# The general-case flag summed on GpSimd rather than on TensorE, with two steps of the front moved, in a one-core layer-norm, autocorrelation and LoRA FFN kernel

## The chip, the cores and the metric

The kernel runs on one core of a Trainium2 chip. The core has five instruction streams that run side by side: TensorE (PE, matmuls), VectorE (DVE), ScalarE (ACT), GpSimd (POOL) and SyncE (SP, which here issues the DMAs). They meet only at semaphores. The metric is the device time of one execution, in microseconds; less is better.

## What is computed

The input `x` is 2 x 2048 tokens of 1024 numbers. In short:

```python
xn = (x - mean(x)) / sqrt(var(x) + 1e-5)               # per token
def qlora(x, wq, A, B):                                # wq is tiled 4 times along its input axis
    return x @ tile(wq, (1, 4)).T + x @ A.T @ B.T * 0.5
g = silu(qlora(silu(qlora(xn, w1q, a1, b1)) * qlora(xn, w3q, a3, b3), w2q, a2, b2))
f = rfft(xn); corr = irfft(f * conj(f))                # autocorrelation of each token
w, delay = top_k(corr, 6)                              # softmax(w) weighs six rotations of xn
s = sum(rotate(xn, delay) * softmax(w))
out = x + s * g
```

The softmax gives all its weight to lag 0 where the peak at lag 0 stands high enough above the others, and then `s` is `xn`. The kernel computes for each token a bound on that gap, and runs the exact, long path (`general`) for a group of tokens only if some token in it fails the test. With these inputs no token fails.

## The kernel before, in words

The 4096 tokens are taken in 8 groups `i` of 512, each of 4 tiles `q` of 128 tokens. The hidden axis of 2752 is taken in 22 pairs `p` (`gb` and `ub` hold the gate and the up half), since each weight matrix repeats four times and only a quarter of its input axis is stored.

Every engine has a stream written out by hand. The streams of group `i` also do the front of group `i+1`, in slots named by the number of the pair:

- PE: `up(i, p)` runs the chains of pair `p`: 12 matmuls, six into each bank. On odd pairs `lora` first adds the low-rank part of two pairs, in four 32-row matmuls. `z2` multiplies the products of four pairs by `a2` into the bank `zb`, in 6-column matmuls. `odd_power` and `lags` compute the autocorrelation bound in the bank `mb`, which `flag_sum` and `z_across` use too. After pair 21 the `down` matmuls of four tiles follow, and among them the last two `z2`.
- ACT: for each pair `gate` (silu); in the slots 2, 8, 14 and 20 (`NORM_AT`) it normalises the four tiles of the next group. In group 0 only three of the four stand there and `normalise(1, 3)` comes behind the tail. ACT also copies the down banks out (`gg`).
- DVE: for each pair `product`, then sums of products; in the slots 1, 7, 13, 19 the statistics of the next group's tiles; in `Z_AT` their projections on the rows of `a1` and `a3` (`project`). Behind the tail come the four projections of tile 3 (`last_projections`), then the flag (`some`), a branch on it, and the final multiply and add.
- POOL: for each tile `spread` (from variance to scale and shift), `differences` and `sums` (the folded inputs of the matmuls). In group 0 it also computes five `w2_low` ahead of tile 3's spread. [...]

The flag goes this way: in slot 16 DVE writes `rest`, for each partition the number of failing tiles. PE sums it over the partitions by a matmul with a matrix of ones behind pair 18 (`flag_sum`, into `mb`), and DVE reads `mb` at the end of the group. `z_across` of the next group waits until that has been read.

A stream is in order, so what stands behind a waiting instruction on its engine waits too. `gate(21)` stands behind slot 20's `normalise`; the last `z2` waits for the product of pair 21; `spread(i+1, 3)` stands behind `sums(i+1, 2)`.

## Time and profile before

| | us |
|---|---|
| median of 3 runs (906.37 to 908.01) | 906.62 |
| the profiled execution, its own time | 906.62 |
| its span, from the first instruction to the last | 904.8 |
| PE busy | 845.1 (93%) |
| DVE busy | 648.2 (72%) |
| POOL busy | 308.1 (34%) |
| ACT busy | 299.1 (33%) |
| mean granted TensorE clock | 0.976 of full |

Groups 1 to 7 start at 181.4, 283.9, 386.5 us and so on, one each 102.5 us. The span runs from the first instruction to the last; the time has 1.8 us more around it. In a timeline row the columns are start, length, engine, line, operation, written tile and read tiles, the sizes, how many instructions were merged, and in brackets how long the engine sat idle before and what released it. A matmul's row is longer than its slot on PE, since matmuls are pipelined: the step between starts is what it takes.

### The profile page before, as it was taken

How to read it: one execution, taken by the hardware profiler on the slowest of the kernel's cores; microseconds unless marked ns; L12 is line 12 of the kernel's file. 1: busy time of each engine (PE TensorE's matmuls, PEld its weight loads, DVE VectorE, ACT ScalarE, POOL GpSimd, SP SyncE). 2: the span in 40 equal slices, each digit the busy share in tenths (PEclk: the TensorE clock that was granted, in tenths of full speed). 3: DMA queues.
4: the chain of work that ended last, by engine and by line, in shares of the span. 5: the costliest groups of instructions: out<-in, count | busy, mean ns of one | idle time of the engine just before them, and what ended most of it. 6: DMA issues, size and time to landing. Idle time of an engine off the chain costs nothing.

```text
span 904.8 us, 11142 instructions
## 1 busy us (share of the span) xinstructions
PE 845.1 (93%) x4042; PEld 440.7 (49%) x4042; DVE 648.2 (72%) x1007; ACT 299.1 (33%) x441; POOL 308.1 (34%) x394
## 2 busy tenths in 40 slices
PE   3769778899999999999999999999999999999996
PEld 3323225644366444844366444844366444854465
DVE  7587897578866887677866788667876878644534
ACT  4654324133232333133232333233332333222231
POOL 5462392244430455044430455034430455100000
PEclk9789989899999999999999999999999999999999
DMA  9816010621125111431125011431124110330003
GB/s 313 232 44 226 7 29 1 169 93 36 30 54 187 30 30 54 123 116 36 30 53 178 33 36 36 130 128 36 30 53 152 59 36 7 89 128 1 0 1 140
DMA packets 53719, 71.53 MB, mean 79 GB/s; under 512 B 37152, under 2 KB 39424, under 8 KB 53392
## 3 DMA queue, kind: packets, MB, share of 16 engines
q1 hardware_dynamic: 53648, 70.69, 25.5%
q8 instruction: 32, 0.52, 0.2%
q14 instruction: 39, 0.32, 0.1%
HBM read 45.51 MB, written 16.78 MB: 69 GB/s over the span
## 4 chain that ended last, share of the span: by engine, by line
PE 65%; DVE 16%; DVEq 7%; issue 5%; ACT 4%; POOL 1%; DMA 0%; ACTq 0%; SPq 0%
PE g L1065 16%; PE u L1065 15%; PE zb L1146 5%; PE g L1170 5%; PE u L1170 5%; DVE junk L680 4%; PE u L1177 4%; PE u L1179 4%; PE g L1177 4%; PE g L1179 4%; DVEq L741 4%; DVE h L725 3%; PE g L1082 2%; ACT sil L508 1%; DVEq L662 1%
## 5 line engine op out<-in xcount | busy, mean ns | idle before, releaser
L508 ACT ACTIVATE sil<-g,winv 128x512 f32<-128x512 f32 (+1 forms) x176 | 120.1, 683 | 294.7 <-PE g L1082 253.3
L1065 PE MATMUL g<-xt,w_h 128*128 128x512 f16 x672 | 204.4, 386 | 9.6 <-DVE w_l L911 6.5
L1065 PE MATMUL u<-xt,w_h 128*128 128x512 f16 x672 | 201.3, 381 | 0.0
L725 DVE SCALAR_TENSOR_TENSOR h<-u,winv,sil 128x512 f32<-128x512 f32 x168 | 125.8, 749 | 99.8 <-ACT sil L508 85.3
L680 DVE CUSTOM_DVE_ANT_0 junk<-xn,abc 128x1024 bf16<-128x1024 f32 x112 | 159.4, 1423 | 6.4 <-issue 2.2
L438 POOL TENSOR_TENSOR ve<-mv,three 128x1 f32<-128x1 f32 x32 | 6.9, 214 | 372.7 <-DVE mv L663 372.7
L1065 PE MATMUL g<-xt,w_l 128*128 128x512 f16 x336 | 129.4, 385 | 0.0
L1065 PE MATMUL u<-xt,w_l 128*128 128x512 f16 x336 | 127.6, 380 | 0.0
L1065 PEld LDWEIGHTS u<-xt,w_h 128*128 128x128 f16 x672 | 66.3, 99 | 81.0 <-issue 3.3
L1065 PEld LDWEIGHTS g<-xt,w_h 128*128 128x128 f16 x672 | 58.6, 98 | 87.7 <-issue 29.6
L859 DVE SCALAR_TENSOR_TENSOR ob<-xr,c_mean,gg 128x1024 f32<-128x1024 f32 x32 | 41.1, 1283 | 79.8 <-ACT gg L508 54.2
L1170 PE MATMUL g<-w_h,hf_h 128*128 128x512 f32 x192 | 80.3, 418 | 3.6 <-DVE hf_l L766 2.4
L1170 PE MATMUL u<-w_h,hf_h 128*128 128x512 f32 x192 | 77.2, 402 | 0.0
L508 ACT ACTIVATE gg<-g 128x512 f32<-128x512 f32 x32 | 19.2, 599 | 162.1 <-PE g L1173 93.8
L737 DVE TENSOR_TENSOR acc<-acc,h 128x512 f32<-128x512 f32 x80 | 64.7, 809 | 0.0
L1177 PE MATMUL u<-w_l,hf_h 128*128 128x512 f32 x160 | 64.0, 400 | 0.0
L1179 PE MATMUL u<-w_h,hf_l 128*128 128x512 f32 x160 | 63.8, 399 | 0.0
L1177 PE MATMUL g<-w_l,hf_h 128*128 128x512 f32 x160 | 63.4, 396 | 0.0
L1179 PE MATMUL g<-w_h,hf_l 128*128 128x512 f32 x160 | 63.2, 395 | 0.0
L1146 PE MATMUL zb<-h,a2st 128*6 128x512 f32 (+1 forms) x352 | 58.4, 603 | 1.7 <-DVE h L725 1.7
L452 POOL TENSOR_TENSOR yh<-xn 128x512 f32<-128x512 f32 x29 | 39.0, 1346 | 56.2 <-ACT xn L508 56.2
L1065 PEld LDWEIGHTS g<-xt,w_l 128*128 128x128 f16 x336 | 33.3, 99 | 41.0 <-issue 2.2
(165 smaller groups left out, 1194.3 us busy)
## 6 DMA issues: line engine op xcount, KB each, us to landing
xr<-in_x SPq DMA_DIRECT2D x34, 512.0 KB, 4.7
out_x<-ob SPq DMA_DIRECT2D x32, 512.0 KB, 2.9
xf<-in_x SPq DMA_DIRECT2D x30, 512.0 KB, 3.7
raw_w<-in_w2t SPq DMA_DIRECT2D x1, 2560.0 KB
raw_w<-in_w1t SPq DMA_DIRECT2D x3, 768.0 KB, 8.2
raw_w<-in_w3t SPq DMA_DIRECT2D x3, 768.0 KB, 10.0
abc<-in_a SPq DMA_DIRECT2D x1, 2048.0 KB, 13.2
xt<-hl SPq DMA_TRANSPOSE x32, 3.3
```

The source lines that it names most:

```text
L452: tt(yh[:], x[:, 0:HALF], x[:, HALF:L], ALU.subtract).then_inc(diff_done, 1)
L508: return nc.scalar.activation(out, in_, f, **kw)
L680: nc.vector.tensor_tensor_reduce(junk[:], normal_buf(i, q)[:], abc[:, r, :], 1.0, 0.0, ALU.mult, ALU.add, zt[:, q, r:r + 1]).then_inc(z_do ...
L725: stt(out=h[0:n, p % NH, :], in0=up, scalar=winv[0:n, 2 * (p // 6) + 1:2 * (p // 6) + 2], in1=sil[0:n, p % 2, :], op0=ALU.mult, op1=ALU.mu ...
L737: o = tt(acc[0:rows, b, :], a, h[0:rows, p % NH, :], ALU.add)
L741: drain()
L859: stt(out=o[:], in0=x[:], scalar=c_mean[:, q:q + 1], in1=gg[:], op0=ALU.subtract, op1=ALU.mult)
L1065: o = mm(bank[:], a, x, start=opens and t == 0, stop=closes and t == len(terms) - 1)
L1146: o = mm(zb[c:c + 6, :], a2st[0:rows, p, :], h[0:rows, p % NH, :], start=n == 0, stop=p + 4 >= NP_)
L1170: mm(bank[:], hf_h[:, n, t], w2_h[:, n, c:c + 512], start=n == 0, stop=False)
L1177: mm(bank[:], hf_h[:, n, t], w2_l[:, n, c:c + 512], start=False, stop=False)
L1179: mm(bank[:], hf_l[:, n, t], w2_h[:, n, c:c + 512], start=False, stop=False)
```

## The change

- The sum of `rest` over the partitions goes from PE (`flag_sum`, gone, with `ones_h`) to POOL: `partition_all_reduce` into `rest_all`, ahead of `spread(i+1, 3)` and, in group 0, ahead of the `w2_low`. `rest` becomes float32. DVE takes the flag from `rest_all`.
- `z_across` waits no more for the flag to be read, but for the last reader of `mb` in the group before (`gap_done`).
- DVE's `last_projections` move behind the flag, into both arms of the branch.
- `z2` of four pairs moves from ahead of `lora` in pairs 7, 11, 15 and 19 to behind the chains of pairs 5, 9, 13 and 17.
- `normalise(1, 3)` stands in slot 20 in group 0 as in the other groups.

```diff
--- before.py
+++ after.py
@@ -9,6 +9,7 @@
 ACT = mybir.ActivationFunctionType
 ALU = mybir.AluOpType
 AX_X = mybir.AxisListType.X
+RADD = bass.bass_isa.ReduceOp.add
 
 P = 128
 L = 1024
@@ -171,8 +172,8 @@
         zp = [sb(f"zp{k}", [P, 4, 4], BF16) for k in range(3)]
         rm = sb("rm", [P, 4], F32)
         gp = sb("gp", [P, 4], F32)
-        rest = sb("rest", [P, 1], BF16)
-        ones_h = sb("ones_h", [P, P], BF16)
+        rest = sb("rest", [P, 1], F32)
+        rest_all = sb("rest_all", [P, 1], F32)
         some = sb("some", [P, 1], I32)
         raw_a2 = sb("raw_a2", [P, NP_, 2], F32)
         v8 = sb("v8", [P, 8], F32)
@@ -264,7 +265,7 @@
         diff_done, ab_done, sum_done, hl_done = sem("diff_done"), sem("ab_done"), sem("sum_done"), sem("hl_done")
         z_done, zs_done, zt_ready, zst_done = sem("z_done"), sem("zs_done"), sem("zt_ready"), sem("zst_done")
         c_ready, sq_done, i_ready, gap_done = sem("c_ready"), sem("sq_done"), sem("i_ready"), sem("gap_done")
-        rest_done, rall_done, flag_read = sem("rest_done"), sem("rall_done"), sem("flag_read")
+        rest_done, rall_done = sem("rest_done"), sem("rall_done")
         g_ready, u_ready, sil_done, mult_done = sem("g_ready"), sem("u_ready"), sem("sil_done"), sem("mult_done")
         acc_done, hfh_done, hfl_done = sem("acc_done"), sem("hfh_done"), sem("hfl_done")
         shift_done, half_done, hft_done, b2h_done = sem("shift_done"), sem("half_done"), sem("hft_done"), sem("b2h_done")
@@ -285,7 +286,7 @@
 
         STATS_AT, NORM_AT = (1, 7, 13, 19), (2, 8, 14, 20)
         Z_AT = {3 + 6 * q + r: (q, r) for q in range(3) for r in range(4)}
-        C_AT, I_AT, FLAG_AT = (5, 9), (11, 15), 18
+        C_AT, I_AT = (5, 9), (11, 15)
 
 
         def front_buf(i, q):
@@ -479,8 +480,7 @@
             for n, value in enumerate((EPS, -0.5, -1.0)):
                 nc.gpsimd.memset(three[:, n:n + 1], value).then_inc(zeroed, 1)
             nc.gpsimd.memset(ones[:], 1.0).then_inc(zeroed, 1)
-            nc.gpsimd.memset(ones_h[:], 1.0).then_inc(zeroed, 1)
-            pool.wait_ge(zeroed, 5)
+            pool.wait_ge(zeroed, 4)
             for q in range(4):
                 spread(0, q)
             sums(0, 0)
@@ -494,6 +494,8 @@
             for i in range(NG):
                 for q in range(4):
                     if q == 3:
+                        pool.wait_ge(rest_done, i + 1)
+                        nc.gpsimd.partition_all_reduce(rest_all[:], rest[:], P, RADD).then_inc(rall_done, 1)
                         for n in range(HN if i == 0 else 0):
                             w2_low(n)
                     if i + 1 < NG:
@@ -630,7 +632,7 @@
                         w2_high(W2_AT[p])
                     if p in C_AT:
                         square(i, C_AT.index(p))
-                    if not last and p in NORM_AT[:3 if i == 0 else 4]:
+                    if not last and p in NORM_AT:
                         normalise(i + 1, NORM_AT.index(p))
                     if p % 4 == 1 and p > 1:
                         folded_high(i, p // 4 - 1)
@@ -639,8 +641,6 @@
                 tail_shifts(i)
                 folded_high(i, HN)
                 z2_copies(i)
-                if i == 0:
-                    normalise(1, 3)
                 for q in range(4):
                     if not last and q == 3:
                         z_copy(i + 1)
@@ -997,7 +997,7 @@
             nc.vector.memset(hf_l[64:P, HN, :].bitcast(F32), 0.0)
             w_tops(2, 6)
             w_scale(2, 6)
-            dve.wait_ge(zeroed, 6)
+            dve.wait_ge(zeroed, 5)
             for i in range(NG):
                 last = i + 1 == NG
                 current(i)
@@ -1027,18 +1027,19 @@
                 if i == 0:
                     w2_tail()
                 z2_stack(i)
-                if not last:
-                    last_projections(i + 1)
                 dve.wait_ge(rall_done, i + 1)
-                ts(some[:], mb[:, 0:1], 0.0, None, ALU.is_gt).then_inc(flag_read, 1)
+                ts(some[:], rest_all[:], 0.0, None, ALU.is_gt)
                 drain()
                 flag = dve.value_load(some[0:1, 0:1])
                 with dve.If(flag > 0):
                     if not last:
+                        last_projections(i + 1)
                         z_split()
                     for q in range(4):
                         general(i, q)
                 with dve.Else():
+                    if not last:
+                        last_projections(i + 1)
                     for q in range(4):
                         multiply(i, q)
                         add_input(i, q)
@@ -1092,8 +1093,6 @@
                     chain(gb[p % 3], 0, p, True, False)
                     chain(ub[p % 3], 1, p, True, False)
                 else:
-                    if p % 4 == 3 and p > 4:
-                        z2(i, p // 4 - 1)
                     lora(i, p)
                     chain(gb[p % 3], 0, p, False, True).then_inc(g_ready, 1)
                     if p < LAST:
@@ -1121,13 +1120,10 @@
                         o = mm(mb[:, DQ * j:DQ * j + DQ], sq[:, c, t], inv[:, 0, :], start=c == 0, stop=c == 1)
                 o.then_inc(i_ready, 1)
 
-            def flag_sum(i):
-                pe.wait_ge(rest_done, i + 1)
-                mm(mb[:, 0:1], ones_h[:], rest[:], start=True, stop=True).then_inc(rall_done, 1)
-
             def z_across(i):
                 pe.wait_ge(zs_done, i)
-                pe.wait_ge(flag_read, i)
+                if i:
+                    pe.wait_ge(gap_done, at_group(i - 1, 2, 2))
                 for q in range(4):
                     o = nc.tensor.transpose(mb[:, q * P:(q + 1) * P], zs[:, q, :], ident[:])
                 o.then_inc(zt_ready, 1)
@@ -1192,7 +1188,7 @@
                                             normal_buf(0, q)[:, k * P:(k + 1) * P], ident[:])
                     if q == 3:
                         o.then_inc(x_ready, 1)
-            pe.wait_ge(zeroed, 5)
+            pe.wait_ge(zeroed, 4)
 
             def w_tops(first, count):
                 pe.wait_ge(wsum_done, first + count)
@@ -1222,12 +1218,12 @@
                         w_tops(2, 6)
                     if i == 0 and p == 1:
                         w_tops_across(2, 6)
+                    if p % 4 == 1 and 4 < p < NP_ - 1:
+                        z2(i, p // 4 - 1)
                     if p in C_AT:
                         odd_power(i, C_AT.index(p))
                     if p in I_AT:
                         lags(i, I_AT.index(p))
-                    if p == FLAG_AT:
-                        flag_sum(i)
                 down(i, 0, range(0, 1))
                 z2(i, ZB - 2)
                 down(i, 0, range(1, 3))
```

POOL, around the end of `sums(i+1, 2)` in group 1 (`hl` is what the sums write, `ve` the first operation of the spread). Before:

```order
L467 TENSOR_TENSOR xq<-yh 128x256 [waits sum_done]
L471 CAST hl<-xq 128x256 [waits sum_done]
L473 TENSOR_TENSOR hl<-xq,hl 128x256 [waits sum_done]
L438 TENSOR_TENSOR ve<-mv,three 128x1 [waits stats_done]
L439 TENSOR_TENSOR nm<-mv,three 128x1
```

Now:

```order
L468 TENSOR_TENSOR xq<-yh 128x256 [waits sum_done]
L472 CAST hl<-xq 128x256 [waits sum_done]
L474 TENSOR_TENSOR hl<-xq,hl 128x256 [waits sum_done]
L498 ISA
L498 ISA rest_all<-rest 128x1 [waits rest_done]
L439 ISA
L439 TENSOR_TENSOR ve<-mv,three 128x1 [waits stats_done]
L440 TENSOR_TENSOR nm<-mv,three 128x1
```

The reduction stands between two ISA instructions without operands, which are of the same kind as the one at the start of POOL's stream before; in group 0 the second of them stands ahead of `w2_low`.

ACT, the end of group 0's pairs (`sil` 64x512 is the silu of pair 21, `zh` and `zq` belong to the tail). Before:

```order
L508 ACTIVATE sil<-g,winv 128x512 [waits mult_done,g_ready] x2
L508 ACTIVATE sil<-g,winv 64x512 [waits mult_done,g_ready]
L508 ACTIVATE hf_h<-acc 128x512 [waits acc_done]
...
L508 ACTIVATE zh_150<-z2f 64x512 [waits zsum_done]
L508 ACTIVATE xn<-xf_66,nm,rs 128x1024 [waits sum_done,z_done,dev_done]
L508 ACTIVATE gg<-g 128x512 [waits dn_ready]
```

Now:

```order
L510 ACTIVATE sil<-g,winv 128x512 [waits mult_done,g_ready] x2
L510 ACTIVATE xn<-xf_66,nm,rs 128x1024 [waits sum_done,z_done,dev_done]
L510 ACTIVATE sil<-g,winv 64x512 [waits mult_done,g_ready]
L510 ACTIVATE hf_h<-acc 128x512 [waits acc_done]
...
L510 ACTIVATE zh_150<-z2f 64x512 [waits zsum_done]
L510 ACTIVATE gg<-g 128x512 [waits dn_ready]
```

`xn` of tile 3 went from behind the tail to ahead of pair 21's silu.

PE, from the end of pair 18's chains in group 1 to `lora` of pair 19. Before:

```order
L1065 MATMUL u<-xt,w_l 128x512
L1126 MATMUL mb<-rest,ones_h 128x1 [waits rest_done]
L1146 MATMUL zb<-h,a2st 6x512 [waits mult_done]
L1146 MATMUL zb<-h,a2st 6x512 x3
L1082 MATMUL g<-zst,bst 128x512
```

Now, from the end of pair 17's chains:

```order
L1066 MATMUL u<-xt,w_l 128x512
L1142 MATMUL zb<-h,a2st 6x512 [waits mult_done]
L1142 MATMUL zb<-h,a2st 6x512 x3
L1066 MATMUL g<-xt,w_h 128x512 [waits mult_done]
...
L1066 MATMUL u<-xt,w_l 128x512
L1083 MATMUL g<-zst,bst 128x512 [waits mult_done]
```

`z2` stands between two chains rather than between the flag and `lora`, and `lora` follows a chain.

## Rows read from the trace of the kernel before

**Rows 1.** The page: busy time by engine, and the chain that ended last.

```profile
PE 845.1 (93%) x4042; PEld 440.7 (49%) x4042; DVE 648.2 (72%) x1007; ACT 299.1 (33%) x441; POOL 308.1 (34%) x394
PE 65%; DVE 16%; DVEq 7%; issue 5%; ACT 4%; POOL 1%; DMA 0%; ACTq 0%; SPq 0%
```

**Rows 2.** Waits of PE (us, times, longest); windows: length, busy, PEclk is granted clock.

```profile
PE mb L1126 <- DVE rest L715: 9.4, 7, 4.2
181.40:283.90 102.50, 101.68 (x500) 53.14 (x498) 77.52 (x121) 32.56 (x50) 37.28 (x48) 1.00 0.25 73
```

**Rows 3.** Timeline of PE, group 1: start, us, engine, line, operation, tiles.

```profile
225.75 0.59 PE L1065 MATMUL u<-xt,w_h 128*128 128x512 f16 x2
226.19 0.38 PE L1065 MATMUL u<-xt,w_l 128*128 128x512 f16 x1
226.49 1.04 PE L1146 MATMUL zb<-h,a2st 128*6 128x512 f32 x8
227.47 0.39 PE L1082 MATMUL g<-zst,bst 32*128 32x512 bf16 x1
...
238.82 0.38 PE L1065 MATMUL u<-xt,w_l 128*128 128x512 f16 x1
240.02 0.18 PE L1126 MATMUL mb<-rest,ones_h 128*128 128x1 bf16 x1 [0.82 <-DVE rest L715]
241.10 0.39 PE L1082 MATMUL g<-zst,bst 32*128 32x512 bf16 x1
...
246.71 0.39 PE L1082 MATMUL g<-zst,bst 32*128 32x512 bf16 x1
```

**Rows 4.** PE in group 0 behind the flag: two windows and two rows.

```profile
122.20:125.40 3.20, 3.20 (x15) 0.54 (x16) 2.70 (x3) 0.69 (x2) 3.20 (x2) 0.50 0.00 0
128.20:131.40 3.20, 3.20 (x16) 1.30 (x14) 3.20 (x3) 0.00 (x0) 3.20 (x2) 1.00 0.00 0
122.24 1.89 PE L1146 MATMUL zb<-h,a2st 128*6 128x512 f32 x8
131.46 0.38 PE L1082 MATMUL g<-zst,bst 32*128 32x512 bf16 x1
```

**Rows 5.** The start: POOL's load of a library, and its first tensor_tensor.

```profile
L438 POOLq MODIFY_POOL_CONFIG  x2: 1/1/1, 1.1 to 1.2; - x2
7.65 0.19 POOL L438 TENSOR_TENSOR ve<-mv,three 128x1 f32<-128x1 f32 x1 [6.49 <-DVE mv L663]
```

**Rows 6.** Timeline of POOL, group 1: end of the sums, start of the spread.

```profile
239.51 0.67 POOL L473 TENSOR_TENSOR hl<-xq,hl 128x256 f16<-128x256 f32 x1
248.59 0.19 POOL L438 TENSOR_TENSOR ve<-mv,three 128x1 f32<-128x1 f32 x1 [8.41 <-DVE mv L663]
```

**Rows 7.** Group 1, pair 21's product on DVE and the last z2 on PE.

```profile
251.72 0.75 DVE L725 SCALAR_TENSOR_TENSOR h<-g,winv,sil 64x512 f32<-64x512 f32 x1 [1.93 <-ACT sil L508]
253.80 1.97 PE L1146 MATMUL zb<-h,a2st 128*6 128x512 f32 x4
```

**Rows 8.** Group 0: w2_low on POOL, pair 21's product, z2_stack, the transposes.

```profile
121.46 14.48 POOL L477 TENSOR_TENSOR w_l<-raw_w,w_h 128x1024 fp32r<-128x1024 f32 x5
139.50 0.75 DVE L725 SCALAR_TENSOR_TENSOR h<-g,winv,sil 64x512 f32<-64x512 f32 x1
153.61 0.75 DVE L766 SCALAR_TENSOR_TENSOR hf_l<-zh,low,z2f 64x512 fp32r<-64x512 f32 x1 [0.70 <-ACT zh L508]
170.51 1.11 PE L1132 MATMUL mb<-ident,zs 128*128 128x128 f32 x4 [4.22 <-DVE zs L698]
```

**Rows 9.** DVE: first projection of tile 3 and the flag, groups 0 and 1.

```profile
154.74 1.23 DVE L680 CUSTOM_DVE_ANT_0 junk<-xn,abc 128x1024 bf16<-128x1024 f32 x1 [0.39 <-ACT xn L508]
161.46 0.15 DVE L1033 TENSOR_SCALAR some<-mb 128x1 int32<-128x1 f32 x1
...
261.37 1.23 DVE L680 CUSTOM_DVE_ANT_0 junk<-xn,abc 128x1024 bf16<-128x1024 f32 x1
266.33 0.15 DVE L1033 TENSOR_SCALAR some<-mb 128x1 int32<-128x1 f32 x1
```

## Prediction

> **What bounds the kernel now.** I read the page first. TensorE (PE) is busy 93% of the span and has most of the chain that ended last, so the time is PE's work plus PE's gaps [rows 1]. Next I read the waits. PE waits for the flag's input (`rest`, VectorE, DVE) 7 times, 9.4 us in all, 4.2 us at the longest [rows 2]. Then I went through the timeline of group 1, which stands for groups 1 to 6: their period is 102.5 us, the clock granted is full (1.00), PE busy 101.68 of 102.50 us [rows 2]. The only gap of note is 0.82 us before the flag's matmul [rows 3]. Group 0 differs: there DVE, ACT and POOL are behind, and PE waits for them at the flag (the 4.2 us) and before the transposes of the projections (4.22 us) [rows 2, 8]. In the last group the flag waits for nothing. So I ask of each edit whether it takes PE work away, or makes one of the slack engines late.
>
> **The change part by part.**
>
> *The flag leaves PE.* In group 1 the last matmul of pair 18 starts at 238.82, so its slot of 0.22 us (225.75 to 226.19 is two slots) ends at 239.04, and z2 could start at 239.13. It starts behind the flag, and the step from one `lora` to the next is not 5.61 us (241.10 to 246.71) plus 0.98 for z2 (226.49 to 227.47), but larger: 241.10 minus 239.13 minus 0.98 leaves **0.99 us** [rows 3]. That goes in groups 1 to 6; in the last, where nothing is waited for, some 0.1.
>
> *z2 moves ahead.* It now stands after the odd pair's chains, so a full-array chain follows it and `lora` then follows a chain. That is one more switch between narrow and full matmuls for each z2. A switch shows as the gap between the end of a chain's slot (226.19 + 0.22 = 226.41) and z2 (226.49), 0.08 us [rows 3]; I take 0.1, four times a group, **+0.4 us** in groups 1 to 7. Its inputs (products of pairs up to 3, 7, 11, 15) are two pairs old either way, so it brings no wait. Without the next point a steady group would gain 0.99 - 0.42 = 0.57 us.
>
> *The flag's sum goes to POOL.* This is the large term. The program built from the change has an instruction without operands ahead of each reduction and another ahead of the next tensor_tensor: 15 more. [...] *A load:* the row before starts at 1.1 us, and the first tensor_tensor behind it comes at 7.65 [rows 5]. That gap also waits for statistics, so a load is anything from 0 to 6.4 us by this row, and could be longer elsewhere. [...] *The reduction:* the trace has none. The nearest rows are 0.19 us (128x1, elementwise [rows 6]) and 14.48 / 5 = 2.9 us (a 128x1024 operation [rows 8]). It has to combine 128 partitions, which is more than the first and less data than the second, so I take 2. Together T = 6.4 + 2 + 6.4 = **14.8 us**; bounds 0.2 and some 20.
>
> [...]
>
> *What T delays in groups 1 to 6.* POOL's sums end at 240.18 and `spread` runs at 248.59, so 8.4 us are free [rows 6]. From the start of `spread` to the end of the product of pair 21 the chain is 248.59 to 251.72 + 0.75, or 3.9 us: spread on POOL, `normalise(i+1, 3)` on ACT in the slot of pair 20, the silu of pair 21 queued behind it on ACT, its product on DVE [rows 6, 7]. PE needs that product for the last z2, which starts at 253.80 [rows 7]. With three more switches POOL is free at 240.5; 240.5 + 14.8 + 3.9 = 259.2. PE would be there at 253.80 - 0.57 = 253.2. **PE stalls 6.0 us.** The break-even is T = 253.2 - 240.5 - 3.9 = 8.8 us. The stall also drops the clock. [...] z2 plus one step of `lora` took 131.46 - 122.24 = 9.22 us there, against 0.98 + 5.61 = 6.59 at full clock: **2.6 us** lost. Behind z2 the DVE tail slides by 259.2 - 252.5 = 6.7 us and PE by more (6.0 + 2.6 - 0.6 = 8.0), so the waits on `z2_read` and `zs_done` stay covered. A steady group costs 8.0 us: **+48 us** in six.
>
> *Projections behind the branch.* They are the same four operations, read the same `xn`, and DVE does flag, branch and projections in series in both orders; POOL's sum is done at some 249, the flag is read at 266 [rows 9]. Nothing, as long as T stays under about 25. The other new wait, `z_across` for `gap_done`, is for a value a whole group old: nothing. The flag_read semaphore goes at no price.
>
> *Group 0.* POOL's five `w2_low` (14.48 us from 121.46) now begin T later: 136.3, end 150.7. In the kernel before `normalise(1, 3)` stood behind the tail in this group; now it stands ahead of pair 21's silu, so pair 21's product ends at 150.7 + 3.9 = 154.6 instead of 139.50 + 0.75 = 140.25 [rows 8]: 14.4 later. The DVE tail up to 153.61 + 0.75 slides along, to 168.7. From there to the transposes it is 170.51 - 154.36 = 16.15 us, of which the projections took 161.46 - 154.74 = 6.7 us while POOL ran beside them, against 266.33 - 261.37 = 5.0 without [rows 8, 9]; `xn` is there long before, which saves another 0.4. 16.15 - 1.7 - 0.4 = 14.0, so the transposes come at 182.7, **+12.2 us**. The flag's 4.2 us are won and lost again, since PE waits for POOL's chain behind it. One `w2_low` ends every 2.9 us and PE reads them one by one, earlier than the product, so they bind less.
>
> *Sum.* 904.8 + 12.2 + 48.0 + 0.3 = 965.3 us of span. The profiled run's own time was 906.62, 1.8 above its span and equal to the median: **967 us, 6.7% slower**. A us in T is worth 7 us in the time.
>
> **Rivals.**
> *One load is free*, for instance the way back, if the usual operations remain resident. T = 8.4, just under the break-even: steady groups gain 0.57 (-3.4), group 0 costs 12.2 - 6.4 = 5.8: 904.8 + 5.8 - 3.4 + 0.3 + 1.8 = 909 us. For it: no row shows a load that something waited for. Against: the built program asks for both. 9%.
> *Both loads are cheap (faster).* Place: POOL between `sums(i+1, 2)` and `spread(i+1, 3)`; it decides below T = 5.7, where group 0 (T - 2.6) costs less than the 3.1 that the others gain. At T = 2.4, 904.8 + 0 - 3.4 + 0.3 + 1.8 = 903.5 us. For it: POOL idles 8.4 us there [rows 6]. [...] 4%. [...]
> *Loads or reduction are longer.* T = 20 gives 967 + 36 = 1003 us; above 1005 I leave 5%. Beyond T of some 25 the flag itself would make DVE wait as well.
> *The price is right and the cover wrong*: ACT's detour hides more, or DVE's tail, slowed by POOL's operations that now run beside it, costs 1 to 2 us a group more: 955 to 980 us, inside the main case.
>
> **How the numbers follow.** Main case, both loads paid: 82%, of it 80 between 935 (T of 10.3) and 1005 (T of 20.2). One free 9%, both cheap 4%, longer 5%. The range 935 to 1005 leaves out 20%, most of it below. A measurement of this kernel can tell some 0.2% (1.8 us) from no change: faster 4%; same 4% (a part of the 909 case, which stands at 0.3%); slower 92%.
>
> **What would show it.** In the profile after: two MODIFY_POOL_CONFIG groups per group of tokens with 6 us behind each before POOL's next operation; ACT's `xn` waiting 6 to 9 us for `nm` once a group; PE waiting for DVE's product at the last z2, about 6 us, seven times, with half the granted clock after it; a period near 110.5 us instead of 102.5; group 0 ending 12 us later; no PE wait at the flag, and 0.1 us more PE switches at each z2. I am wrong if POOL's `ve` follows `rest` within 8 us, if the silu of pair 21 doesn't wait, or if the time lies in one group rather than spread evenly over seven.

## The result, and the profile after

The changed kernel takes 960.9 us (959.4 to 963.8) where the kernel before takes 907.3 us in the same series: a ratio of 1.0595, interval 1.0566 to 1.0625. The prediction was 967 us, between 935 and 1005. The profiled execution of the changed kernel has a span of 958.4 us, against 904.8.

The page of the changed kernel first: busy time, the chain that ended last, and two lines of its list of waits.

```profile
PE 868.9 (91%) x4034; PEld 444.6 (46%) x4034; DVE 640.9 (67%) x1007; ACT 298.6 (31%) x441; POOL 301.3 (31%) x401
PE 58%; DVE 15%; issue 11%; DVEq 7%; SPq 3%; ACT 3%; POOL 3%; DMA 0%; ACTq 0%; POOLq 0%
...
PE zb L1142 <- DVE h L725: 35.5, 7, 5.6
ACT xn L510 <- POOL nm L444: 102.7, 21, 20.9
```

POOL is no busier than before (301.3 us against 308.1 [rows 1]); who reads only the busy column sees nothing. What moved is the chain: PE's share fell from 65% to 58%, "issue" rose from 5% to 11% and POOL from 1% to 3%. "Issue" is time in which an engine waited for nothing that the profile shows. And PE, with 8 instructions fewer, is 24 us busier: it ran part of its work at a lower clock (mean granted clock 0.949, against 0.976).

Where that invisible waiting lies is plain in POOL's timeline of group 1, the place of rows 6.

```profile
246.13 0.67 POOL L474 TENSOR_TENSOR hl<-xq,hl 128x256 f16<-128x256 f32 x1
252.98 0.40 POOL L498 PARTITION_ALL_REDUCE rest_all<-rest  x1 [6.18 <-issue]
260.21 0.18 POOL L439 TENSOR_TENSOR ve<-mv,three 128x1 f32<-128x1 f32 x1 [6.83 <-issue]
```

The last of the sums ends at 246.80. POOL then stands 6.2 us with nothing to show, reduces for 0.4 us, stands another 6.8 us, and only at 260.21 comes the 0.18 us operation which the other engines need. That makes T = 13.4 us here, and a mean of 13.7 in groups 1 to 6 (13.4 to 14.4). The instructions without operands, MODIFY_POOL_CONFIG in the trace, have next to no time of their own. Those at the line of `ve`, as the view of that line groups them (durations in ns: shortest, median, longest):

```profile
L439 POOLq MODIFY_POOL_CONFIG  x14: 1/83/83, 1.0 to 805.8; - x14
```

The last of them starts at 805.8, where group 6's reduction ends, and `ve` comes at 813.14. What such an instruction does is shown by no run. Rows 5 and the prediction call it a load; here **load** stands for it and the time that POOL is idle behind it.

The wait goes down the chain that the prediction names. ACT, DVE and PE in group 1, a row of each:

```profile
261.40 1.24 ACT L510 ACTIVATE xn<-xf,nm,rs 128x1024 f32<-128x1024 f32 x1 [7.97 <-POOL nm L444]
...
263.24 0.75 DVE L725 SCALAR_TENSOR_TENSOR h<-g,winv,sil 64x512 f32<-64x512 f32 x1 [7.35 <-ACT sil L510]
...
264.05 3.67 PE L1142 MATMUL zb<-h,a2st 128*6 128x512 f32 x4 [4.57 <-DVE h L725]
```

From `ve` at 260.21 to the end of the product at 263.99 is 3.8 us (3.9 in the prediction). PE got to its last z2 at 259.48 and stood 4.57 us. The same four matmuls took 1.97 us before [rows 7] and take 3.67 now, which is the clock (granted 0.50 in the window from 264 on). Windows of the changed kernel (length, then busy time of PE, PEld, DVE, ACT, POOL, granted clock, DMA):

```profile
256.00:260.00 4.00, 3.48 (x20) 2.18 (x12) 0.00 (x0) 0.00 (x0) 0.00 (x0) 1.00 0.00 0
260.00:264.00 4.00, 0.00 (x0) 0.00 (x0) 0.76 (x2) 2.58 (x4) 2.34 (x5) 0.94 0.00 0
264.00:268.00 4.00, 3.95 (x5) 0.54 (x6) 3.27 (x4) 1.64 (x3) 3.73 (x4) 0.50 0.00 0
268.00:272.00 4.00, 4.00 (x13) 3.12 (x13) 2.45 (x3) 2.33 (x4) 2.78 (x4) 0.70 0.77 183
272.00:276.00 4.00, 4.00 (x19) 3.22 (x18) 0.90 (x2) 0.06 (x1) 0.00 (x0) 1.00 0.65 120
298.02:408.60 110.58, 105.62 (x496) 54.39 (x495) 77.79 (x121) 32.00 (x49) 36.82 (x49) 0.95 0.22 67
```

PE stands from 259.5 to 264.05, starts again at half clock (0.50), and is back at 1.00 in the window from 272 on. The last window is one whole group: 110.6 us, where rows 2 have 102.5.

To compare kernels I use the start of PE's transposes (`z_across`), which lie once in each group 0 to 6. Before they came at 170.5, 275.4, 377.9, ... 788.3; now at 177.4, 288.6, 399.7, ... 841.5. The five steps from group 1 to group 6 are the **steady period**: (788.32 - 275.40) / 5 = 102.58 before, (841.52 - 288.58) / 5 = 110.59 now. So 6.9 us of the 53.6 arose up to the transposes in group 0, 6.2 in the step to group 1, 5 x 8.0 = 40.0 in the five steady steps, and 0.4 behind the last.

### The profile page after: what moved, and what is told of

It is laid out like the page before. It is cut to its first block, busy times and chain, and to the rows that moved or that the text cites. A ratio compares the mean times of both kernels' runs of the same rounds, so it can differ in the third digit from the quotient of the medians.

```text
span 958.4 us, 11140 instructions
## 1 busy us (share of the span) xinstructions
PE 868.9 (91%) x4034; PEld 444.6 (46%) x4034; DVE 640.9 (67%) x1007; ACT 298.6 (31%) x441; POOL 301.3 (31%) x401
## 4 chain that ended last, share of the span: by engine, by line
PE 58%; DVE 15%; issue 11%; DVEq 7%; SPq 3%; ACT 3%; POOL 3%; DMA 0%; ACTq 0%; POOLq 0%
PE g L1066 14%; PE u L1066 13%; PE zb L1142 4%; PE g L1166 4%; PE u L1166 4%; DVEq L741 4%; DVE junk L680 4%; DVE h L725 4%; PE u L1173 3%; PE g L1173 3%; PE g L1175 3%; PE u L1175 3%; PE g L1083 2%; ACT sil L510 2%; DVE acc L737 1%
## 5 line engine op out<-in xcount | busy, mean ns | idle before, releaser
L680 DVE CUSTOM_DVE_ANT_0 junk<-xn,abc 128x1024 bf16<-128x1024 f32 x112 | 155.5, 1388 | 32.2 <-issue 28.6
L1142 PE MATMUL zb<-h,a2st 128*6 128x512 f32 (+1 forms) x352 | 70.2, 639 | 35.5 <-DVE h L725 35.5
L1166 PE MATMUL g<-w_h,hf_h 128*128 128x512 f32 x192 | 83.0, 432 | 9.9 <-POOL w_l L478 9.9
L510 ACT ACTIVATE xn<-xf,nm,rs 128x1024 f32<-128x1024 f32 x29 | 35.9, 1239 | 102.7 <-POOL nm L444 102.7
L1173 PE MATMUL u<-w_l,hf_h 128*128 128x512 f32 x160 | 66.2, 414 | 0.0
L1173 PE MATMUL g<-w_l,hf_h 128*128 128x512 f32 x160 | 66.1, 413 | 0.0
L1175 PE MATMUL u<-w_h,hf_l 128*128 128x512 f32 x160 | 66.0, 412 | 0.0
L1175 PE MATMUL g<-w_h,hf_l 128*128 128x512 f32 x160 | 65.9, 412 | 0.0
L1166 PEld LDWEIGHTS g<-w_h,hf_h 128*128 128x128 f32 x192 | 38.5, 201 | 39.5 <-issue 30.1
```

The source lines that it names most:

```text
L510: return nc.scalar.activation(out, in_, f, **kw)
L680: nc.vector.tensor_tensor_reduce(junk[:], normal_buf(i, q)[:], abc[:, r, :], 1.0, 0.0, ALU.mult, ALU.add, zt[:, q, r:r + 1]).then_inc(z_do ...
L1142: o = mm(zb[c:c + 6, :], a2st[0:rows, p, :], h[0:rows, p % NH, :], start=n == 0, stop=p + 4 >= NP_)
L1166: mm(bank[:], hf_h[:, n, t], w2_h[:, n, c:c + 512], start=n == 0, stop=False)
L1173: mm(bank[:], hf_h[:, n, t], w2_l[:, n, c:c + 512], start=False, stop=False)
L1175: mm(bank[:], hf_l[:, n, t], w2_h[:, n, c:c + 512], start=False, stop=False)
```

## The experiments

Ten kernels were run, in three series. The kernel before stood at 907.5, 907.8 and 907.7 us beside them.

### The reduction out, all else as changed

```diff
-                        nc.gpsimd.partition_all_reduce(rest_all[:], rest[:], P, RADD).then_inc(rall_done, 1)
...
-                dve.wait_ge(rall_done, i + 1)
-                ts(some[:], rest_all[:], 0.0, None, ALU.is_gt)
+                dve.wait_ge(rest_done, i + 1)
+                ts(some[:], rest[:], 0.0, None, ALU.is_gt)
```

> The changed kernel without the sum over partitions: no reduction and no loads on POOL; DVE takes the flag from each partition's own count (the sum over partitions is left out). Theory A (POOL's detour of 13.4 us ahead of tile 3's spread is the whole loss): groups 1 to 6 fall from 110.6 us to about 102.0 (102.5 less 0.99 for the flag's place on PE, plus 0.42 for the switches of z2), and the time is 902 to 905 us. Rival B (the moved steps cost too: projections behind the branch, tile 3's normalise ahead of pair 21, z2 between chains): above 912 us, with a period over 103 us or with group 0 more than 5 us longer than in the kernel before.

Measured: 905.0 us, ratio to the kernel before (as in all that follow) 0.9973 (0.9964 to 0.9983). That is the upper edge of theory A's range, and far from B's. So 55.9 us, more than the whole loss, hang on one instruction of 0.4 us a group and on the some 13 us that POOL is idle around it. The steady period is 102.48: not the 102.0 expected, since PE now waits at the transposes for DVE's `zs`, in four of the six groups behind group 0. Two of these rows, groups 1 and 3:

```profile
273.80 0.66 PE L1126 MATMUL mb<-ident,zs 128*128 128x128 f32 x4 [1.32 <-DVE zs L696]
...
478.90 0.66 PE L1126 MATMUL mb<-ident,zs 128*128 128x128 f32 x4 [0.97 <-DVE zs L696]
```

### The kernel before, with only the sum moved to POOL

What belongs to the moved sum stays as in the change: `rest` in float32, and `z_across` waiting for `gap_done`.

```diff
                     if q == 3:
+                        pool.wait_ge(rest_done, i + 1)
+                        nc.gpsimd.partition_all_reduce(rest_all[:], rest[:], P, RADD).then_inc(rall_done, 1)
...
-                    if p == FLAG_AT:
-                        flag_sum(i)
```

> The kernel before with the one edit that the sum moves to POOL, at the place of the change; z2, projections and normalise(1, 3) stay. Theory A: the period goes from 102.5 to about 110.2 us (the same stall, without the 0.42 us of switches), and group 0 grows by under 3 us, since normalise(1, 3) is still behind the tail: 950 to 956 us. Rival B: well below 945 us, with the rest of the loss in the moved steps.

Measured: 947.9 us, ratio 1.0456 (1.0435 to 1.0478), a steady period of 109.54. POOL's detours are 13.2 to 14.1 us, as in the changed kernel. The moved sum alone gives 40.6 of the 53.6 us. In group 0 nothing is lost at the transposes (170.51, as before). What is missing to the expected range lies in the steady groups: their period is 109.54 us where 110.2 was expected. The changed kernel is 13.0 us slower than this one, and by the two traces 6.9 of that lie at the transposes in group 0. That led to the next one.

### The changed kernel, `normalise(1, 3)` back behind the tail in group 0

```diff
-                    if not last and p in NORM_AT:
+                    if not last and p in NORM_AT[:3 if i == 0 else 4]:
...
+                if i == 0:
+                    normalise(1, 3)
```

> The changed kernel with normalise(1, 3) put back behind group 0's tail. Theory A: groups 1 to 7 as in the changed kernel; group 0 shorter, since the product of pair 21 no longer waits for the five w2_low: 4 to 7 us won, 954 to 957 us. Rival C (PE waits for w2_low itself in group 0, wherever the normalise stands): under 2 us won, 959 us or more.

Measured: 950.9 us, ratio 1.0493 (1.0469 to 1.0517): 10 us won, more than expected. The transposes of group 0 come at 168.76 instead of 177.45. Pair 21's product is at 130.99 again instead of 147.94, as ACT no longer holds its silu behind a normalise that waits for POOL. PE still waits for POOL in group 0, for the `w2_low` this time:

```profile
137.49 0.76 PE L1168 MATMUL g<-w_h,hf_h 128*128 128x512 f32 x1 [10.58 <-POOL w_l L478]
```

The four executions scatter from 947.2 to 954.1 us, and the profiled one is the fastest: its span is 13.2 us shorter than the changed kernel's. Of these, 8.7 lie at group 0's transposes and 4.5 in the six steps behind them, where the sum of T over the groups 1 to 6 is 2.6 us smaller (loads 1.2 less ahead of the reductions, 1.5 less behind them). From kernel to kernel the parts are: the sum on POOL 40.6, the two moves of z2 and the projections 3.0 (947.9 to 950.9), the normalise in group 0's slot 20 another 10.0. The 3.0 is not shown, since the intervals of the two ratios overlap (1.0435 to 1.0478, and 1.0469 to 1.0517).

### The cold clock taken out

22 added matmuls keep PE at work while it would wait for pair 21's product.

```diff
+                if n == ZB - 1 and i + 1 < NG:
+                    pe.wait_ge(gap_done, at_group(i, 2, 2))
+                    for _k in range(22):
+                        mm(mb[:], wt_h[0][:, 0, 0:P], wt_h[1][:, 0, 0:512], start=True, stop=True)
                 pe.wait_ge(mult_done, at_pair(i, pairs[-1]))
```

> The changed kernel, with 22 added matmuls (128x512, results unused) that PE issues while it would otherwise wait for the product of pair 21, at each of the seven stalls. They take 22 x 0.22 = 4.8 us at full clock, against a stall of 5.1 us (mean of six). Nothing is left out. Theory A (each stall of 5.1 us costs another 3.5 us because PE's granted clock falls to 0.50 behind it): the product comes as late as before, the clock stays at 1.00, the distance from the last z2 to the transposes goes back from 24.5..25.8 to some 21.6 us, and seven groups win about 3.5 us each, minus the tenths by which the added matmuls overrun: 936 to 943 us, steady period 107. Theory B (the distance grew because DVE's tail is slower beside POOL's work, the clock is only its companion): PE waits at z_across instead, 956 to 961 us, period still 110.6.

Measured: 944.1 us, ratio 1.0411 (1.0383 to 1.0439), steady period 107.61. It is 1 us above the range of theory A and far from B's. Group 1 (the windows' columns are as above):

```profile
260.02 4.92 PE L1142 MATMUL mb<-w_h 128*128 128x512 f16 x22
264.88 1.97 PE L1146 MATMUL zb<-h,a2st 128*6 128x512 f32 x4
...
262.00:266.00 4.00, 4.00 (x17) 1.34 (x16) 2.34 (x3) 3.41 (x5) 2.73 (x3) 1.00 0.00 0
266.00:270.00 4.00, 4.00 (x16) 2.63 (x15) 2.58 (x3) 1.29 (x3) 3.71 (x5) 1.00 0.30 47
```

The last z2 takes 1.97 us again, to the hundredth what it took before the change [rows 7], and the clock is 1.00 all through. A group wins 110.59 - 107.61 = 3.0 us net. Of the gain 0.6 us a group is taken back at the transposes, where PE has caught up with DVE (waits of 0.17, 1.24, 0.48 and 0.96 us in the five steps). That would make the cold clock worth 3.5 us a group, but POOL's detour is also 0.4 us a group shorter in this trace, and no run ties that to the added matmuls. So by this run it is worth some 3.1 to 3.5 us. The whole won 16.8 us and not 7 x 3. In group 0 the matmuls win nothing: from the last z2 to the transposes it is 28.7 us with and without them, as PE waits for DVE there. And these transposes come 2.3 us later (179.71), since POOL's sums end 2.2 us later ahead of them, before any added matmul.

### The detour made twice

```diff
+                        nc.gpsimd.partition_all_reduce(rest_all[:], rest[:], P, RADD).then_inc(first_done, 1)
+                        pool.wait_ge(first_done, i + 1)
+                        tt(rest_two[:], rest_all[:], rest_all[:], ALU.add).then_inc(first_done2, 1)
+                        pool.wait_ge(first_done2, i + 1)
-                        nc.gpsimd.partition_all_reduce(rest_all[:], rest[:], P, RADD).then_inc(rall_done, 1)
+                        nc.gpsimd.partition_all_reduce(rest_all[:], rest_two[:], P, RADD).then_inc(rall_done, 1)
```

> The changed kernel, with POOL's detour done twice: reduction, one 128x1 tensor_tensor, reduction again, then the usual work. Theory A (each switch of POOL between the reduction and ordinary work costs a load of 6 to 7 us, each time): POOL's time between sums(i+1, 2) and spread(i+1, 3) goes from 13.4 to about 27 us, and beyond the break-even of 8.8 us each us costs 7 us in the whole: 7 x 13.6 = 95 more, less a few where the clock's loss is the same whatever the stall's length: 1045 to 1060 us. Theory B (a load is long only while the code is not yet near, a repeated switch within microseconds is cheap): T grows by under 3 us, 961 to 980 us.

Measured: 1054.8 us, ratio 1.1629 (1.1602 to 1.1656). POOL in group 1, from the last of the sums (which ends at 260.59) to the spread:

```profile
266.61 0.40 POOL L500 PARTITION_ALL_REDUCE rest_all<-rest  x1 [6.02 <-issue]
273.94 0.18 POOL L502 TENSOR_TENSOR rest_two<-rest_all 128x1 f32<-128x1 f32 x1 [6.94 <-issue]
279.91 0.40 POOL L504 PARTITION_ALL_REDUCE rest_all<-rest_two  x1 [5.78 <-issue]
287.42 0.18 POOL L441 TENSOR_TENSOR ve<-mv,three 128x1 f32<-128x1 f32 x1 [7.11 <-issue]
```

Four waits of 5.8 to 7.1 us. The second use, some 7 us behind the first, pays as much as the first (5.78 us against 6.02 ahead of the reduction, 7.11 against 6.94 behind it). T is 26.8 us, 13.4 more than in the changed kernel's group 1, and the kernel is 93.9 us slower: 7.0 us in the time for each us of T, which is the slope of the prediction.

### The same detour where nobody waits

The kernel before with POOL's sum, but behind `sums(i+1, 3)`, the last that POOL does in a group.

```diff
                         sums(i + 1, q)
+                    if q == 3:
+                        pool.wait_ge(rest_done, i + 1)
+                        nc.gpsimd.partition_all_reduce(rest_all[:], rest[:], P, RADD).then_inc(rall_done, 1)
```

> The kernel before, with the flag's sum on POOL but placed behind sums(i+1, 3), the last of POOL's work in a group, instead of ahead of spread(i+1, 3). Theory A (the loads cost only where somebody waits for POOL): in a steady group POOL ends at 259.5, load and reduction end at 266.1, DVE reads the flag at 266.3, and the load back ends 19 us before POOL's next work at 292: no stall, and 0.99 us won in each of six groups by PE's flag matmul being gone. In group 0 POOL ends at 165.1, so DVE has the sum at 171.7 instead of reading the flag at 161.5, and the transposes come 10 us later. 904.8 - 6 + 10.2 + 1.8 = 911, range 907 to 915 us. Theory B (a load slows the engines wherever it stands, by what it takes of a shared path, and not by its place in POOL's queue): 8 us a group as with the reduction early, 945 to 960 us.

Measured: 914.6 us, ratio 1.008 (1.0051 to 1.0108), against 947.9 with the sum early. The load ahead of the reduction is as long (5.8 to 6.2 us), and the steady period is 102.02. POOL, DVE and PE in group 1, then PE in group 0:

```profile
276.18 1.25 POOL L505 PARTITION_ALL_REDUCE rest_all<-rest  x1 [5.90 <-issue]
...
277.46 0.15 DVE L1036 TENSOR_SCALAR some<-rest_all 128x1 int32<-128x1 f32 x1 [0.29 <-POOL rest_all L505]
...
286.30 0.66 PE L1132 MATMUL mb<-ident,zs 128*128 128x128 f32 x4 [0.46 <-DVE zs L701]
...
181.62 1.11 PE L1132 MATMUL mb<-ident,zs 128*128 128x128 f32 x4 [16.29 <-DVE zs L701]
```

DVE waits 0.3 us for the sum and PE 0.5 us at the transposes, so the steady groups keep 0.56 us of the 0.99 hoped for. All that is lost is in group 0, where POOL's own work ends late and the transposes come 11.1 us later (181.62 against 170.51 [rows 8]); 10 us were expected. This run tells place from price: the loads cost what stands behind them, and beyond that a few tenths of a us a group (102.02 against 101.57 in the kernel with the flag later on PE, below). The load back isn't seen here, since POOL waits for DVE's statistics in any case (behind group 1's reduction `ve` comes at 302.95, `[25.52 <-DVE mv L666]`).

### What the other parts do, without the reduction

Two kernels go on from the one without the reduction (905.0 us). The first puts the projections ahead of the branch again:

```diff
                 z2_stack(i)
+                if not last:
+                    last_projections(i + 1)
...
-                    if not last:
-                        last_projections(i + 1)
```

> The changed kernel without the reduction (the flag is made from each partition's own remainder; the sum over partitions is left out), and with the last projections ahead of the flag and the branch, as before the change. With the projections behind the branch it took 905.0 us, with PE waiting for DVE's zs 0.4 to 1.3 us a group at the transposes. Theory A (that wait comes from the order: DVE waits 3.4 to 5.2 us for its instructions behind the branch, and the projections used to be done before that, when they were done the z split followed at once): nothing is won by DVE since flag, branch and projections are in series both ways; still 904 to 906 us, waits at z_across unchanged. Theory B (the projections behind the branch cost DVE extra, by a second fetch of code or by POOL's operations running beside them): the waits go, each group gets its 0.57 us, 900.5 to 903 us.

Measured: 903.6 us, ratio 0.9953 (0.9939 to 0.9968). The steady period is 102.00 instead of 102.48, and PE waits at the transposes in group 0 alone. 903.6 us lies between the ranges of the two theories. The waits, which A said would stay, are gone but for group 0, and a steady group has its 0.58 us, as B had it: the order is not free in this kernel. DVE's timeline of group 1, first with the projections behind the branch, then with them ahead:

```profile
258.77 0.15 DVE L1029 TENSOR_SCALAR some<-rest 128x1 int32<-128x1 f32 x1
264.10 1.22 DVE L678 CUSTOM_DVE_ANT_0 junk<-xn,abc 128x1024 bf16<-128x1024 f32 x1 [5.18 <-issue]
```

```profile
265.12 0.15 DVE L1031 TENSOR_SCALAR some<-rest 128x1 int32<-128x1 f32 x1
268.60 1.28 DVE L857 SCALAR_TENSOR_TENSOR ob<-xr,c_mean,gg 128x1024 f32<-128x1024 f32 x1 [3.34 <-issue]
```

Behind the branch DVE stands 5.18 us in the one order and 3.34 in the other. Why is not shown by any run. It is not the whole of the wait at the transposes either: with the projections behind the branch, the long waits of groups 1 and 3 (5.18 and 4.71 us) go with PE's longest (1.32 and 0.97), but in groups 5 and 6 DVE stands 3.56 us and PE still waits 0.46 and 0.44.

The second kernel also puts z2 back ahead of `lora`:

```diff
                 else:
+                    if p % 4 == 3 and p > 4:
+                        z2(i, p // 4 - 1)
                     lora(i, p)
...
-                    if p % 4 == 1 and 4 < p < NP_ - 1:
-                        z2(i, p // 4 - 1)
```

> The changed kernel without the reduction (each partition's own remainder makes the flag; the sum over partitions is left out), with the projections ahead of the branch (903.6 us, steady period 102.00), and in addition z2 back ahead of lora in the odd pair's slot, so that the two narrow operations stand side by side. Theory A (each z2 on its own adds a switch between narrow and full matmuls, 0.1 us, four a group): the steps of lora with a z2 go from 6.69 back to 6.59 us, the period to 101.58, span 897.5: 899 to 901.5 us. Theory B (the switches are hidden by what else PE waits for): 902.5 to 904 us. If A holds, the change's three parts on PE and DVE together, without the reduction, won 0.1 us a group where leaving the flag out alone would win 1.0.

Measured: 900.8 us, ratio 0.9923 (0.9909 to 0.9936), period 101.62 (101.58 expected). The step of `lora` with a z2 in it is 6.59 us in the old place (its rows start at 235.16 and 241.75) and 6.69 in the new one (232.69 to 239.38 in the kernel ahead of this one): one switch more is 0.1 us, four times a group.

The projections' move was then also made alone, in the kernel before:

```diff
                 z2_stack(i)
-                if not last:
-                    last_projections(i + 1)
...
+                    if not last:
+                        last_projections(i + 1)
```

> The kernel before with one part of the change alone: the last projections behind the flag's branch (in both branches) instead of ahead of the flag. Nothing is left out. Theory A (behind the branch DVE waits 5.2 us for its instructions instead of 3.4 us, as the two kernels without a reduction showed: 5.18 and 3.34 us in group 1): zs is ready 1.8 us later than its 274.59 in group 1, PE's transposes at 275.40 have 0.8 us to spare, so PE waits some 1 us there in each group: 909 to 914 us, DVE's longest wait for instructions ahead of junk some 5 us. Theory B (the order is free, as the prediction had it; the 0.48 us a group seen without the reduction were chance): 906.5 to 908.5 us.

Measured: 907.67 us beside 907.69, ratio 0.9998 (0.9989 to 1.0007). My theory A is refuted as to the time. DVE's wait behind the branch is up to 5.2 us here too, but 3.66 in group 1, and PE waits at the transposes in two groups behind group 0 (0.83 and 0.28 us). The steady period is 103.06, again 0.48 longer, while the transposes of group 0 come 1.3 us earlier. In the two traces that doesn't quite cancel: the last transposes come 1.4 us later, and the profiled execution took 908.06 us, at the upper end of its eleven, where that of the kernel before took 906.62. So the 0.48 us a group is not clear of scatter here. For the changed kernel it doesn't matter, since its PE doesn't wait at the transposes in any group but 0.

### The flag later on PE

The wait ahead of the flag's matmul can also be taken away with one number in the kernel before: the matmul behind pair 20 instead of 18.

```diff
-        C_AT, I_AT, FLAG_AT = (5, 9), (11, 15), 18
+        C_AT, I_AT, FLAG_AT = (5, 9), (11, 15), 20
```

> The kernel before with one number changed: the flag's matmul on PE stands behind pair 20 and not behind pair 18. If PE's wait for rest was a wait of place and no more, the step of 0.99 us in groups 1 to 6 falls to 0.1 and the period to 101.7 us; group 0 is held by DVE's backlog and wins 0 to 4 us: 898 to 902 us, against 907 for the kernel before. Rival: the wait hides another one (the product of pair 18 or 19 on DVE), and the time stays within 1 us of the kernel before.

Measured: 899.8 us, ratio 0.9923 (0.9906 to 0.9939), steady period 101.57. No kernel of the study is clearly faster (the last one without the reduction has the same ratio), and nothing is left out in this one. PE's wait for `rest` (9.4 us in all [rows 2]) is gone from the list of waits. The span is 6.9 us shorter, of which 0.7 lie up to the transposes in group 0 and 6.2 in the six steps behind them, as expected.

## Why the prediction was right

*The detour.* T was put at 6.4 + 2 + 6.4 = 14.8 us and is 13.7 in the mean of six groups. The loads are 6.0 to 6.4 ahead of the reduction and 6.8 to 7.4 behind it; the reduction, which I put at 2 us between rows of 0.19 and 2.9, is 0.40 (once 0.71, and 1.05 to 1.34 where it is the last thing in groups 1 to 6). So it lies by the lower row. No run shows the two terms of 6.4 us as such: they were the author's estimate from one row, and what the runs showed in their place is POOL idle for 6.0 to 7.4 us behind each MODIFY_POOL_CONFIG in groups 1 to 6. That row could have been a wait for statistics. In the changed kernel's trace the same place at the program's start reads `[7.32 <-issue]`, without a releaser, so there it was not the statistics that ended last.

Moving the sum alone to POOL cost 40.6 us in the whole kernel; the matmul that it replaced takes 0.18 us [rows 3].

*The stall.* Predicted 6.0 us, measured 4.5 to 5.6, mean 5.1 in groups 1 to 6. With T = 13.7 the prediction's own formula gives 4.9. The break-even wasn't measured; the slope of 7 us for a us of T was (the detour made twice).

*The cold clock.* This term was undersized: 2.6 us predicted, 3.0 net by the added matmuls, and 8.00 + 0.57 - 5.16 = 3.4 by difference (5.16 is the mean stall of groups 2 to 6). It can also be read from the rows: from the last z2 to the transposes it is 25.0 us in the mean of groups 2 to 6 (24.5 to 25.8), against 21.6 before, which is 3.4 again. The 2.6 came from group 0 behind a stall of 4.2 us [rows 4], where PE was back at full clock within 6 us (0.50 up to 125.4, 1.00 at 128.2). In group 1 the window of 264 to 268 is at 0.50 and that of 268 to 272 at 0.70; in group 2 both 374 to 378 and 378 to 382 are at 0.50, and full clock comes from 386 on. The loss doesn't follow the length of the stall. By the distance to the transposes, the stalls of 5.58 and 5.62 us (groups 3 and 6) cost 3.0 and 2.9 us, those of 4.96 and 5.12 (groups 2 and 5) cost 4.2 and 4.0, and the stalls of 18 to 19 us with the detour made twice cost 2.9 to 4.1. Group 6 of the changed kernel, and group 1 with the detour made twice:

```profile
816.98 3.67 PE L1142 MATMUL zb<-h,a2st 128*6 128x512 f32 x4 [5.62 <-DVE h L725]
841.52 0.60 PE L1128 MATMUL mb<-ident,zs 128*128 128x128 f32 x4
...
291.26 3.67 PE L1148 MATMUL zb<-h,a2st 128*6 128x512 f32 x4 [17.99 <-DVE h L731]
316.99 0.60 PE L1134 MATMUL mb<-ident,zs 128*128 128x128 f32 x4
```

So in these runs each stall cost one such loss, not a share of its length. Why it is 2.9 us one time and 4.1 another, no run tells.

*The steady group.* 8.0 us predicted and 8.0 measured, but partly by luck: the stall was 0.8 us shorter and the clock's share 0.8 longer. The gain of 0.57 us that stands against them is confirmed by the kernels without the reduction: the flag off PE gives 102.58 - 101.62 = 0.96 (0.99 predicted), z2's new place costs 102.00 - 101.62 = 0.38 (0.42).

*Group 0.* Predicted +12.2 us at the transposes, measured +6.9. This is the step that failed. The product of pair 21 ends at 148.7 and not at 154.6, and three things make the 6 us: POOL's sums end 1.5 us earlier than before, T is 1.5 us shorter, and the five `w2_low` take 11.63 us and not 14.48 [rows 8]. From the product to the transposes it is then 28.8 us where the prediction had 28.1, so 5.3 us are left. The rows:

```profile
133.31 11.63 POOL L478 TENSOR_TENSOR w_l<-raw_w,w_h 128x1024 fp32r<-128x1024 f32 x5 [7.01 <-issue]
144.91 0.18 POOL L439 TENSOR_TENSOR ve<-mv,three 128x1 f32<-128x1 f32 x1
...
147.94 0.75 DVE L725 SCALAR_TENSOR_TENSOR h<-g,winv,sil 64x512 f32<-64x512 f32 x1 [18.06 <-ACT sil L510]
```

The last of these rows says why, though it was only read and not tested: DVE stands idle for 18 us beside them, where in the kernel before it was at work. The windows of the five (columns as above), in the changed kernel and in the one before:

```profile
133.30:144.90 11.60, 7.82 (x26) 4.22 (x26) 0.00 (x0) 0.00 (x0) 11.59 (x5) 0.68 0.00 0
121.50:135.90 14.40, 12.61 (x52) 4.62 (x52) 13.60 (x13) 3.69 (x5) 14.40 (x5) 0.78 0.00 0
```

With the added matmuls and with the detour made twice, where DVE is idle there too, they take 11.63 and 11.64 us. In all the kernels whose DVE goes on they take 14.12 to 14.48. ACT stands idle beside them in the same three kernels, so that it is DVE and not ACT is not shown. I had carried over a duration that was measured beside a busy neighbour, to a place where my own argument said the neighbour would wait. PE's wait ahead of the transposes is 2.8 instead of 4.2 us, and their row is 0.66 us instead of 1.11 long [rows 8]; from their start to the start of group 1 it is 9.98 us instead of 10.75, which gives another 0.8 us back in the step to group 1.

*PE in group 0* waited 10 us for the first `w2_low`, where I wrote that they bind less than the product. That holds with the normalise in slot 20, as changed; with it put back, the same wait is what is left.

*Projections behind the branch* were put at nothing. In time that is right (0.9998). In the traces DVE stands behind the branch up to 1.8 us longer (5.18 us against 3.34), with nothing that the profile shows, which I hadn't seen, and an earlier group 0 may pay for it.

*Sum.* Group 0 is 5.3 us below the prediction, the six steps 46.3 instead of 48.0, the rest as foreseen: 965.3 - 5.3 - 1.7 + 0.1 = 958.4 us of span, which is what was measured.

## What to carry to other kernels

Ask of an instruction on POOL not how long it runs but what the built program puts beside it: here a 0.40 us reduction between two MODIFY_POOL_CONFIG was a 13.7 us hole, half of it behind the reduction, and none of it in the busy column. Compare that hole with the slack of what stands behind it in the queue (here 8.4 us idle, and 8.8 to the break-even that the prediction worked out). Place decided here: the same detour cost 40.6 us ahead of the spread and 6.8 us as the last thing in a group. And before moving a small operation that is waited for to another engine, try to issue it later on its own: one number won 0.8%.

## What the runs showed of the hardware that I had not expected

- The way back costs more than the way there: 6.7 to 7.8 us of idle time ahead of an ordinary tensor_tensor, 5.7 to 6.4 ahead of the reduction, in groups 0 to 6 of the five kernels that make the detour ahead of `spread`. It stands at every such place in them, also where the same operation had ended 6 to 7 us before (5.8 to 6.2 us ahead of the second reduction, with the detour made twice).
- A stall of 4.5 to 5.6 us costs another 2.9 to 4.2 us through the clock (mean 3.4), and one of 18 to 19 us no more than that (2.9 to 4.1). Keeping PE at work on matmuls whose result nobody reads won 16.8 us of 960.9.
- A 128x1024 operation on POOL takes 2.33 us with DVE idle and 2.8 to 2.9 us with DVE at work (five in 11.63 us, against 14.12 to 14.48). ACT is idle in the same kernels as DVE, and neither was tested alone.
- DVE stands 3.3 to 5.2 us behind a branch with nothing that the profile shows (groups 0 to 6; with the sum moved alone only in group 0). Such waits of over 4.1 us come only where the projections stand first behind it, but there too most are 3.3 to 3.9. No run tells why.
